# GRU turns: the step of h is written in two halves of its rows, and each half is multiplied by itself

## The edit

DVE writes each step of h by two subtractions, of row blocks 0 and 1 and of row blocks 2 and 3, and each raises the semaphore. PE adds a gate in two sets of eight matmuls: the first eight wait for the first half, the other eight for the second. DVE's own use of the step, in turn 6, waits for both.

```diff
+HALVES = 2
...
-                def add(to, weights, columns):
+                def add(to, weights, columns, rows=range(KD)):
 
                     for m in range(KD):
-                        for k in range(KD):
+                        for k in rows:
                             ins = nc.tensor.matmul(to[:, m, :], weights[:, k, m * P:(m + 1) * P], columns[:, k, :],
...
                         else:
-                            pe.wait_ge(h_step_done[b], c * FINE + k - EXACT)
-                            step = h_step(b, k)
+
+                            pe.wait_ge(h_step_done[b], HALVES * (c * FINE + k - EXACT - 1) + 1)
+                            add(bank[b][gate], g.u_hi[:, gate], h_step(b, k), range(KD // HALVES))
+                            pe.wait_ge(h_step_done[b], HALVES * (c * FINE + k - EXACT))
+                            add(bank[b][gate], g.u_hi[:, gate], h_step(b, k), range(KD // HALVES, KD)).then_inc(done[b], 1)
+                            return
...
-                            dve.wait_ge(h_step_done[b], c * FINE + k - EXACT)
+                            dve.wait_ge(h_step_done[b], HALVES * (c * FINE + k - EXACT))
                             nc.vector.tensor_tensor(rh_step(b, k), r[b][:], h_step(b, k), ALU.mult
...
-                                nc.vector.tensor_tensor(h_step(b, k + 1), before(state(b, k)),
-                                                        before(h16[b] if k == EXACT else state(b, k - 1)), ALU.subtract
-                                                        ).then_inc(h_step_done[b], 1)
+                                for rows in (slice(0, KD // HALVES), slice(KD // HALVES, KD)):
+                                    nc.vector.tensor_tensor(h_step(b, k + 1)[:, rows], before(state(b, k))[:, rows],
+                                                            before(h16[b] if k == EXACT else state(b, k - 1))[:, rows],
+                                                            ALU.subtract).then_inc(h_step_done[b], 1)
```

## The program it belongs to

```python
vz, vr, vh = video @ C_z + b_z, video @ C_r + b_r, video @ C + b
xz, xr, xh = seq @ W_z, seq @ W_r, seq @ W
def step(h, xs):
    z = sigmoid(xzt + h @ U_z + vz)
    r = sigmoid(xrt + h @ U_r + vr)
    hh = tanh(xht + r * h @ U + vh)
    h_new = (1.0 - z) * h + z * hh          # U_r, U_z, U are 512 x 512
    return h_new, h_new
_, out_t = scan(step, h0, xs)                # 2048 steps for each of two sequences
```

## Baseline

| | |
|---|---|
| time, median of 3 runs | 2073.39 us (2072.81 to 2074.5) |
| profiled execution, own time / span | 2070.41 us / 2068.6 us |
| PE busy, whole span | 1873.7 us (91%) |
| DVE busy, whole span | 1229.2 us (59%) |
| ACT busy, whole span | 963.4 us (47%) |
| mean granted TensorE clock | 0.979 |
| all adds with the step of h or r*h (L1388, steps) | 4096 matmuls, 254.8 us busy, PE idle before them 76.5 us |

### Its profile

The page is one execution under the profiler, slowest core; times in us unless marked ns, Lnnn a source line. Parts: engine busy times, 40 slices in busy tenths (PEclk is TensorE's granted clock), DMA queues, the critical chain, the costliest instruction groups (busy, mean ns, idle before and its releaser), DMA issues. The chain is left out here.

```text
span 2068.6 us, 41662 instructions
## 1 busy us (share of the span) xinstructions
PE 1873.7 (91%) x16645; PEld 1590.8 (77%) x16645; DVE 1229.2 (59%) x2034; ACT 963.4 (47%) x1639; POOL 189.7 (9%) x243
## 2 busy tenths in 40 slices
PE   6899999999998999968998988888888888888886
PEld 5688888888877888836776767888888888888785
DVE  5562333323336555544555546888888888888887
ACT  5410111101115555532354245777777777777776
POOL 0037400000000111141221100000000000000000
PEclk9999999999999999989999999999999999999999
DMA  7487611011125444446675643111111111111112
GB/s 275 186 323 260 237 41 41 5 36 41 41 65 190 153 152 153 136 172 237 217 246 185 210 166 103 63 61 61 61 61 61 61 61 61 61 61 61 61 61 71
DMA packets 144135, 248.08 MB, mean 120 GB/s; under 512 B 43110, under 2 KB 80486, under 8 KB 138171
## 3 DMA queue, kind: packets, MB, share of 16 engines
q1 hardware_dynamic: 125578, 186.46, 26.8%
q0 software_dynamic: 18480, 60.57, 8.2%
HBM read 131.91 MB, written 115.08 MB: 119 GB/s over the span
## 5 line engine op out<-in xcount | busy, mean ns | idle before, releaser
L1388 PE MATMUL gate_b<-steps,u_hi 128*128 128x128 f16 x4096 | 254.8, 219 | 76.5 <-DVE steps L1709 72.3
L1388 PEld LDWEIGHTS gate_b<-steps,u_hi 128*128 128x128 f16 x4096 | 230.4, 98 | 96.5 <-DVE steps L1709 85.6
L1633 DVE TENSOR_TENSOR_SCAN h_b<-keep_b,gain_b 128x520 f32<-128x520 f32 (+1 forms) x224 | 278.1, 1242 | 15.5 <-DVE gain_b L1690 3.0
L621 DVE TENSOR_TENSOR work<-work,sh_factor 128x512 f32<-128x512 f32 x64 | 44.0, 688 | 347.1 <-PE sh_factor L417 327.1
L468 ACT ACTIVATE work<-sh_up 128x512 f32<-128x512 f32 x64 | 38.3, 598 | 445.1 <-PE sh_up L417 445.1
L1388 PE MATMUL gate_b<-h_b,u_hi 128*128 128x128 f16 x2560 | 166.5, 219 | 13.9 <-DVE h_b L1633 11.0
L1388 PEld LDWEIGHTS gate_b<-h_b,u_hi 128*128 128x128 f16 x2560 | 147.2, 97 | 35.8 <-DVE h_b L1633 32.8
L1085 PE MATMUL in_bank<-in_x_lo,w_hi 128*128 128x512 f32 x384 | 152.9, 398 | 0.0
L1129 ACT ACTIVATE shares_kept<-in_bank,gate_bias 128x512 f32<-128x512 f32 x48 | 32.9, 685 | 189.7 <-PE in_bank L1086 175.7
L922 DVE TENSOR_TENSOR hidden_parts<-rt_x_turn,hidden_parts 128x512 fp32r<-128x512 f32 x71 | 49.1, 692 | 102.1 <-ACT hidden_parts L879 102.1
L1551 ACT ACTIVATE x_cols<-gate_b 128x512 f32<-128x512 f32 x128 | 76.5, 597 | 68.6 <-PE gate_b L1388 68.6
(11 more groups left out here) (257 smaller groups left out, 4367.1 us busy)
## 6 DMA issues: line engine op xcount, KB each, us to landing
share_in_b<-input_shares SPq DMA_DIRECT2D x34, 768.0 KB, 6.9
input_shares<-shares_kept SPq DMA_DIRECT2D x24, 1024.0 KB, 4.5
x_sorted<-work SPq DMA_DIRECT2D x1, 18432.0 KB, 48.0
x_cols<-x_sorted SPq DMA_DIRECT2D x71, 256.0 KB, 2.6
routed_rows<-x_cols POOLq DMA_DIRECT2D x71, 256.0 KB, 2.4
work<-in_x_dram SPq DMA_DIRECT2D x8, 1024.0 KB, 5.8
work<-in_x_dram POOLq DMA_DIRECT2D x32, 256.0 KB, 3.1
shared_t<-x_cols SPq DMA_DIRECT2D x8, 1024.0 KB, 5.3
```

What stands on the lines that cost most here:

```text
L621: nc.vector.tensor_tensor(hidden[j % 2], bent[j % 2], factor[j % 2][:], ALU.mult).then_inc(hid_step, 1)
L1388: ins = nc.tensor.matmul(to[:, m, :], weights[:, k, m * P:(m + 1) * P], columns[:, k, :], start=False, stop=m == KD - 1 and k == KD - 1, s ...
L1633: return nc.vector.tensor_tensor_scan(flat(to), flat(keep), flat(gain), 0.0, ALU.mult, ALU.add)
```

## Timing with the edit

The kernel needs nearly the same time, 0.21% less.

The changed kernel takes 2069.46 us (median of 20 runs, 2067.98 to 2073.37) against 2074.11 us for the kernel before (20 runs, 2072.36 to 2078.15): 4.65 us less, a ratio of 0.9979 with a 95% interval of 0.9972 to 0.9985. The prediction was 2069 us. The profiled execution took 2068.47 us, with a span of 2066.7 us.

A forecast was written before the change was run, and what follows sets the result against it. In the GRU's fine turns PE and DVE were taken to share the bound. Gains of 0.27 us twice less 0.14 and 0.07 make 0.33 us a chunk, 5.3 over 16, perhaps 1 us lost to waits: 2069 us, range 2064 to 2076.

The forecast's parts named there:

- The size of a half: DVE's subtraction of h: 256 columns take an estimated 0.42 us against 0.69 us for 512, first half ready 0.27 us sooner.
- The overlap of two neighbours: On DVE, a second neighbouring 512-column instruction starts 0.08 us before the first ends; second half ends about 0.07 us later.
- PE doesn't stop between the halves: On PE, eight matmuls last about as long as the gap between the halves, so PE should not stop there.
- The microsecond that the prediction held ready for the added waits on PE: The added waits on PE may take back some of the 5.3 us gain, perhaps 1 us.
- Turn 4 gains 0.27 us: r*h of b1 waits 0.54 us for a sigmoid hanging on PE's R; chain gains 0.27 us, extra DVE starts vanish.
- Turn 5 costs 0.14 us: The candidate of b0 waits for DVE alone, PE idling 0.26 us before it; two extra starts cost 0.14 us.
- Turn 6 costs 0.07 us for b0 and gains 0.27 us for b1: DVE runs without a gap, b0's extra start costs 0.07 us; Z of b1 starts 0.27 us sooner, next chunk hanging on it.
- The sum: Per chunk of the GRU: 0.27 - 0.14 - 0.07 + 0.27, so 0.33 us gained, 5.3 us over 16 chunks.
- The number: Whole kernel: 2069 us predicted, range 2064 to 2076; chance of faster by over 0.2% 0.52, within 0.2% 0.31.
- The way to the other side: DVE alone sets the pace; six extra starts a chunk add 6.7 us, 2080 us; slower by over 0.2% given 0.17.

## Afterwards

### Why the prediction was right

**The main cause.** The kernel became 4.65 us faster (ratio 0.9979, 0.9972 to 0.9985) because, at two places in each chunk of 128 time steps, the path to the next result runs over PE, and PE now starts on the first half of a step 0.27 us sooner; DVE's extra instruction starts give 0.20 us a chunk of that back. A chunk went from 50.52 to 50.19 us. With halves only where PE is on the path (turn 4, and stream b1 in turn 6), and the other steps in one instruction that raises the semaphore by 1, a chunk lasted 49.97 us and the kernel took 2064.98 us, ratio 0.9959 (0.9946 to 0.9973); with halves in turn 5 alone it took 2076.14 us, ratio 1.0010 (1.0001 to 1.0019).

**The size of a half: right.** The prediction put 0.42 us on a subtraction of 256 columns, worked out from a 512-column one (0.69 us) and a 4-column copy (0.16 us). The halves took 422 ns, the pair 0.76 us, so the first half is there 0.27 us sooner and the second 0.07 us later. (The overlap of two neighbours, put at 0.08 us, is 0.09 us by the rows that it was taken from, 2 x 0.69 - 1.29; the pair ended where it was forecast.) The Trainium skill, on the page "Perfetto Trace Analysis" (section "Optimizing Scalar/DVE Operations"), gives DVE some 60 ns of overhead for each instruction on SBUF, and about twice that in the profiled latency of one. In the trace an extra start cost 0.07 us, near the first, and a 4-column copy shows 0.16 us, somewhat above the second.

**PE doesn't stop between the halves: right.** The 32 matmuls that follow a step took 1.96 us before and after. The prediction had eight matmuls last about as long as the gap between the halves; by these rows they last some 0.49 us (an estimate, a quarter of the 1.96 us) and the gap is 0.34 us (0.76 - 0.42), so PE is still at work when the second half comes. With two sets of matmuls on PE but a whole step from DVE, the sigmoid still began 1.11 us after the first matmul, against 1.10 us before. The microsecond that the prediction held ready for the added waits on PE was not seen in those rows.

**Turn 4 gains 0.27 us: right in size, with one link wrong.** The prediction led the path from PE's R of b1 over its sigmoid to r*h of b1 on DVE, where DVE stood idle for 0.54 us. The sigmoid did come 0.26 us sooner after the step of b0 (4.53 us before, 4.27 after), and the idle time took in the two extra starts. But r*h of b1 doesn't lead to the gain that ends the turn. That gain waits for ScalarE: behind the same sigmoid ScalarE squares the steps for 1.90 us, and only then comes the tanh of b0's candidate, 2.39 us after the sigmoid began, before and after; the gain follows 0.62 us later in both. DVE stands idle for 0.96 us ahead of it in both. Both ways begin at that sigmoid, so the turn ended 0.26 us sooner all the same.

**Turn 5 costs 0.14 us: right.** DVE alone leads to the candidate of b0 there. PE began the first gate of the turn sooner too, but waited it all away again: 0.59 us ahead of the candidate's matmuls instead of 0.26, and the turn took 0.13 us longer. With halves in this turn alone it was 0.13 us longer as well, and the whole kernel 1.8 us slower.

**Turn 6 costs 0.07 us for b0 and gains 0.27 us for b1: right.** The step of b1 comes 0.07 us later, but Z's matmuls start 0.48 us after the subtraction begins instead of 0.75. From there the next chunk follows PE: to the step of b0 in its turn 4 it is 28.3 us both before and after, so the start that Z has won is kept, and b0's later copy costs nothing.

**The sum: right within what was measured.** 0.27 - 0.14 - 0.07 + 0.27 is 0.33 us a chunk, 5.3 us over 16, and the trace has 0.33 us; the times show 4.65 us, and their interval (0.9972 to 0.9985 of 2074 us) reaches from 3.1 to 5.8 us. The factor of 16 was a little too large, as both ends of the loop give less: in the first chunk PE is still at work when the step of turn 4 comes, and the turn gains nothing (6.98 us before, 6.97 after), and behind the last chunk there is no next one that Z could start sooner. From the first step to the last copy of a state the traces have 784.20 us before and 779.49 after, 4.71 us less.

**The number: right, in part by luck.** The forecast of 2069 us takes some 4.3 us (5.3 less 1) off a start of 2073.39 us (3 runs); measured were 4.65 us off 2074.11 us (20 runs). The 4.3 us come so near because two errors work against each other: the 1 us held ready for waits on PE was not seen, and the 0.6 us that the ends of the loop fall short (5.3 against 4.71 us) was not counted.

**The way to the other side.** The prediction's strongest way to a slower kernel was that PE's earlier starts are all waited away and six extra starts of 0.07 us a chunk make 2080 us. That price is real: with DVE's halves and PE waiting for both, the kernel took 2079.48 us, ratio 1.0025 (1.0016 to 1.0034), and a chunk 50.87 us. It didn't come to that because PE's start at the first half more than pays at two of the places.

What stays open: the gain of turn 4 and that of b1 in turn 6 were not run apart from each other; that each is some 0.27 us is read from the timelines (7.54 to 7.27 us, 0.75 to 0.48 us with halves at these places alone), and only their sum was tried by itself.

### What to carry to other kernels

Cutting an instruction in two lets the next engine start sooner by half of its columns (0.27 us here) and costs its own engine one more start (0.07 us); at each place ask which of the two engines the next result hangs on, and cut only where the path runs on over the engine that reads the halves. The sum of a wait doesn't tell that: in the fastest kernel here PE waited 58.4 us for the steps (1320 to 2060 us), in the whole change 55.5 us, and the former was some 4 us faster. The Trainium skill says on the page "Perfetto Trace Analysis" (section "Optimizing Scalar/DVE Operations") that breaking up instructions may let work be completed sooner where ScalarE or VectorE aren't saturated but cause bubbles on other engines; the runs agree, and show both answers inside one loop, turn by turn: 0.13 us lost in a turn that DVE fills, 0.26 us gained in one where DVE has idle time to spare.

### What the runs showed of the hardware that was not expected

A subtraction on DVE that raises its semaphore by 2 started 0.06 us later after the scan ahead of it than one that raises it by 1 (1.43 us from the scan's start against 1.37 for b0, 1.33 against 1.27 for b1). With six of them a chunk lasted 50.84 us, 0.32 more than before, nearly the 0.35 us that six extra instructions cost. When only the count was changed to 1 (and the values waited for with it), the lateness was gone, and the kernel with halves in turn 4 and for b1 in turn 6 went from 2069.33 to 2064.98 us, the one with halves in turn 5 from 2080.24 to 2076.14 us.

The traces show what lies in between. In the kernel before, each of the 96 subtractions carries its last wait itself; each of the 96 that rise by 2 carries none, and a semaphore instruction of DVE's program just ahead does the waiting. The subtraction starts 0.045 us (median) after that instruction has ended. Below are the semaphore instructions of one source line, a wait ahead of the subtractions (DVEq is DVE's sequencer; shortest, median and longest in ns). The kernel before:

```profile
L1655 DVEq EVENT_SEMAPHORE  x45: 21/21/21, 1322.3 to 2048.6; - x45
```

The kernel with six rises of 2 a chunk, same line of the source:

```profile
L1660 DVEq EVENT_SEMAPHORE  x90: 21/646/1274, 1326.1 to 2058.4; - x90
```

With the count back at 1 this line has 45 again, and the subtractions of whole steps carry their waits. Why the wait is taken off the instruction no row shows. The Trainium skill's page "Trainium Kernel Development and Optimization" (section "Key Constraints") has compute semaphores rise by 1; here a rise by 2 worked, at that price.
